# Two-batch attention and expert block: scores start on the first batch's q and k, the second batch's projections move into the score tiles, and the first batch's later layers are reordered

## The edit

- Prologue: the second batch's softmax, and its share of the first cross-attention, come behind the first batch's. The first scores wait for the first batch's q, k and one group of spread keys. 20 zero matmuls stand where 48 stood.
- Tiles: the values of the first batch and the transposes, q, k and v of the second are made at tiles 4 to 24. Three copies out of PSUM are on ScalarE and one (k) on VectorE.
- First batch's chain, tiles 72 to 125: the sums of squares come from `bn_stats` on VectorE in place of `Square` on ScalarE; GpSimd does an addition, two normalisations and the splitting and scaling of weights; the gate (a tanh of the difference of two logits in place of a softmax) and the top two are found inside the tiles.
- Behind the tiles: the two chosen experts have a semaphore each, and their weights are prepared by VectorE and GpSimd together.

The diff, cut:

```diff
+NATIVE = [(b, g) for b in range(B) for g in range(G)]
...
-PV_LAG = 2
-
-WARM = (2, 5, 0, 5, 0, 17, 19)
-
-VALUES_AT = 3
-
-ACT_AT = dict(squares=76, gelu_z=82, copy_xT1=94, relu_key=100, cross_exp=108, cross_prT=110, copy_xT2=120)
-DVE_AT = dict(scale_w2=49, halve_w1=58, copy_oT=72, norms=82, self_add=86, normalise1=94, softmax_in=105, softmax_out=111, cross_add=117, normalise2=120)
-PE_AT = dict(combine=76, transposes1=97, keys=100, cross_scores=105, cross_prT=114, cross_av=117, transposes2=122)
-POOL_AT = dict(norm_z=18, rstd1=20, rstd2=27)
-
-ACT_UNIT = dict(copy_oT=0, squares=0, gelu_z=2, copy_coefT0=2, copy_xT1=5, relu_key=5, cross_exp=6, cross_prT=6, copy_xT2=9, gate_exp=10, copy_coefT=14)
-PE_STEP = dict(values_b=0, combine=0, turn_coef0=4, transposes1=10, keys=11, cross_scores=12, cross_prT=15, cross_av=15, transposes2=19, gate_logits=20, turn_coef=27)
+TILES = J * QUADS
+
+WARM = (2, 3, 8, 7)
+
+PV_TICK = {q: J * q + 11 for q in range(QUADS)}
+PV_TICK.update({17: 85, 18: 86})
+PV_AT = {tick: q for q, tick in PV_TICK.items()}
+
+ACT_AT = dict(v0=1, copy_xT=5, take_q1=17, take_v1=22, gelu_z=81, copy_xT1=94, relu_key=97, cross_exp=103, cross_prT=106,
+              copy_xT2=118, gate_tanh=122)
+DVE_AT = dict(take_k1=14, spread1=24, halve_w1=36, copy_oT=72, z_stats0=77, z_stats1=78, z_small=79, ln1=87,
+              softmax_in=103, softmax_out=106, cross_add=111, ln2=112, halve_x3=120, gate_logit=122, gate_top=125)
+PE_AT = dict(values0=4, transposes=7, k1=14, q1=18, values1=23, combine=76, transposes1=96, keys=99, cross_scores=102,
+             cross_prT=109, cross_av=111, transposes2=120, gate_logits=122)
+POOL_AT = dict(halve_w1=9, scale_w2=11, norm_z=18, self_add=19, rstd1=21, rstd2=27, halve_x3=30)
+
+ACT_UNIT = dict(gelu_z=2, copy_coefT0=3, copy_xT1=5, relu_key=6, cross_exp=6, cross_prT=7, copy_xT2=11,
+                gate_tanh=11, copy_coefT=15)
+PE_STEP = dict(values_b=0, combine=0, turn_coef0=5, transposes1=11, keys=12, cross_scores=13, cross_prT=17, cross_av=18,
+               transposes2=23, gate_logits=23, turn_coef=31)
...
+            def normalise(kind, b):
+                pool.wait_ge(rstd_done[kind], b + 1)
+                for t in range(T):
+                    nc.gpsimd.tensor_scalar(xn[:, b, t], xr[:, b, t], mv[:, b, t, 0:1], rstd[:, b, t:t + 1],
+                                            ALU.subtract, ALU.mult).then_inc(xn_done[kind], 1)
...
+            def self_add(b):
+                pool.wait_ge(gelu_done, T * b + T)
+                nc.gpsimd.tensor_tensor(xr[:, b], xr[:, b], gz[:, b], ALU.add).then_inc(added, 1)
+
+            def halve_main():
+
+                pool.wait_ge(w1_cut, 1)
+                nc.gpsimd.tensor_copy(w1mh[:], keyT[:, 1])
+                nc.gpsimd.tensor_tensor(w1ml[:], w1[:, 0:H], keyT[:, 1], ALU.subtract).then_inc(w1_halved, 1)
+
+            def scale_main():
+
+                pool.wait_ge(gates_ready, 1)
+                pool.wait_ge(ld_w2, 32)
+                nc.gpsimd.tensor_scalar(w2_main[:], w2[:, 0:H], a_sb[:, 0:1], None, ALU.mult).then_inc(main_scaled, 1)
+
+            def halve_x3(b):
+
+                pool.wait_ge(x3_cut, b + 1)
+                nc.gpsimd.tensor_copy(x3h[:, b], keyT[:, b])
+                nc.gpsimd.tensor_tensor(x3l[:, b], x3T[:, b], keyT[:, b], ALU.subtract).then_inc(x3_halved, 1)
+
+            def choose(b, k):
+
+                pool.wait_ge(top_done, b + 1)
+                e = pool.value_load(top_i[0:1, b, k:k + 1], min_val=0, max_val=E - 1)
+                nc.gpsimd.tensor_copy(b1s[:, b, k], rest_sb[:, bass.ds(e * C + REST["b1"][0] + C, C)])
+                nc.gpsimd.tensor_tensor(w2s[:, b, k], w2[:, bass.ds(e * H + H, H)],
+                                        gate[:, b, k:k + 1].broadcast_to([P, H]), ALU.mult)
+                pool.wait_ge(w1e_cut, 2 * b + k + 1)
+                nc.gpsimd.tensor_copy(w1sh[:, b, k], spare[:, b, k])
+                nc.gpsimd.tensor_tensor(w1sl[:, b, k], w1[:, bass.ds(e * H + H, H)], spare[:, b, k],
+                                        ALU.subtract).then_inc(chosen[b][k], 1)
+
...
-            def take_qk(b):
-                for which, ready, src in ((1, k_mm, K_BANK), (0, q_mm, Q_BANK)):
-                    act.wait_ge(ready, b + 1)
-                    nc.scalar.activation(left[:, b, which], bank[src[b]][:], ACT.Copy,
-                                         scale=QK_SCALE[which]).then_inc(raw_done, 1)
+            def take_q(b):
+                act.wait_ge(q_mm, b + 1)
+                nc.scalar.activation(left[:, b, 0], bank[Q_BANK[b]][:], ACT.Copy, scale=QK_SCALE[0]).then_inc(q_done, 1)
+
+            def take_k(b):
+                act.wait_ge(k_mm, b + 1)
+                nc.scalar.activation(left[:, b, 1], bank[K_BANK[b]][:], ACT.Copy, scale=QK_SCALE[1]).then_inc(k_done, 1)
+
+            def take_v(b):
+                act.wait_ge(v_mm, b + 1)
+                nc.scalar.activation(v[:, b].rearrange("p t j c -> p (t j c)"), bank[V_BANK[b]][:],
+                                     ACT.Copy).then_inc(v_done, 1)
...
-            def squares(b):
-                act.wait_ge(z_mm, b + 1)
-                for half in range(2):
-                    nc.scalar.activation(sq[:, b, 4 * half:4 * half + 4].rearrange("p a d -> p (a d)"),
-                                         bank[Z_BANK[b][half]][:], ACT.Square).then_inc(sq_done, 1)
-
...
+            def gate_tanh(b):
+
+                act.wait_ge(lead_done, b + 1)
+                nc.scalar.activation(lead[:, b, 1:2], lead[:, b, 0:1], ACT.Tanh, scale=0.5).then_inc(tanh_done, 1)
...
-            for b in range(B):
                 cross_prT("cross0", b)
             copy_xT("self", 0)
-            take_qk(0)
-            copy_xT("self", 1)
-            take_qk(1)
-            for b in range(B):
-                act.wait_ge(v_mm, b + 1)
-                nc.scalar.activation(v[:, b].rearrange("p t j c -> p (t j c)"), bank[V_BANK[b]][:], ACT.Copy).then_inc(v_done, 1)
-
-
-            for i in range(QUADS * J):
+            take_k(0)
+            take_q(0)
+
+
+            for i in range(TILES):
                 tile_exp(i)
-                if i == ACT_AT["squares"]:
-                    squares(0)
+                if i == ACT_AT["v0"]:
+                    take_v(0)
+                if i == ACT_AT["copy_xT"]:
+                    copy_xT("self", 1)
+                if i == ACT_AT["take_q1"]:
+                    take_q(1)
+                if i == ACT_AT["take_v1"]:
+                    take_v(1)
...
-            gate_exp(0)
+                if i == ACT_AT["gate_tanh"]:
+                    gate_tanh(0)
-                if u == ACT_UNIT["copy_oT"]:
-                    act.wait_ge(pv_done, B * G * T)
-                    nc.scalar.activation(oT[:, 1], bank[OT_BANK[1]][:], ACT.Copy).then_inc(oT_done, 1)
-                if u == ACT_UNIT["squares"]:
-                    squares(1)
...
-            def prep_rest():
+            def prep_weights():
+
                 dve.wait_ge(ld_rest, 16)
+                for which, name in enumerate(("wq", "wk")):
+                    heads = rw(name).rearrange("p (d j g) -> p j d g", d=DH, j=J)
+                    last = nc.vector.tensor_copy(wqk[:, which].rearrange("p (j d g) -> p j d g", j=J, d=DH), heads)
+                last.then_inc(wqk_done, 1)
                 dve.wait_ge(key2_mm, 1)
                 link(nc.vector.tensor_scalar(key2[:], bank[5][:, 0:B * KV], rw("bx"), 0.0, ALU.add, ALU.max))
                 nc.vector.tensor_scalar(key2[:], key2[:], rw("dx"), None, ALU.mult).then_inc(key2_done, 1)
-                for which, name in enumerate(("wq", "wk")):
-                    heads = rw(name).rearrange("p (d j g) -> p j g d", d=DH, j=J)
-                    last = nc.vector.tensor_copy(wqk[:, which].rearrange("p (j g d) -> p j g d", j=J, g=G), heads)
-                last.then_inc(wqk_done, 1)
+            def prep_masks():
+
+                dve.wait_ge(const_done, 2)
+                link(nc.vector.tensor_copy(iota_f[:], iota_u[:]))
+                link(nc.vector.tensor_scalar(group_i[:], row_i[:], G - 1, None, ALU.bitwise_and))
+                link(nc.vector.tensor_copy(group_f[:], group_i[:]))
+                nc.vector.tensor_scalar(in_group[:], iota_f[:, 0:G], group_f[:, 0:1], None,
+                                        ALU.is_equal).then_inc(in_group_done, 1)
                 nc.vector.tensor_copy(wof[:, 0:D], rw("wo"))
                 dve.wait_ge(wof_mm, 1)
                 nc.vector.tensor_copy(wof[:, D:], bank[6][:, 0:D]).then_inc(prep_done, 1)
...
-            def spread_keys(b):
-
-                dve.wait_ge(raw_done, 2 * b + 1)
-                for g in range(G):
-                    nc.vector.tensor_scalar(kz[:, b, g], left[:, b, 1], in_group[:, g:g + 1], None,
-                                            ALU.mult).then_inc(kz_done, 1)
+            def spread_keys(n):
+
+                b, g = NATIVE[n]
+                dve.wait_ge(in_group_done, 1)
```

(318 more changed lines are left out.)

70 lines of the change are left out of this document (24 added, 46 removed).

## What the kernel has to compute

```python
x = x + L0_xattn(ln(x), ctx)      # softmax((ln(x) Wq' + bq)(ctx Wk' + bk)' / 32) ctx
x = x + L0_ffn(ln(x))             # self-attention, 16 heads of width 8, softmax over q:
#   scores = einsum('bqd,bkd->bkq', q, k) / sqrt(128); attn = softmax(scores, -1)
#   out = einsum('bkq,bkv->bqv', attn, v); z = l2norm(out @ Wo); z = l2norm(z @ Wff); gelu(z)
x = x + L1_xattn(ln(x), ctx)      # one linear + relu for both sides, softmax, times ctx
x = x + L1_ffn(ln(x))             # h = gelu(x @ W1 + b1) @ W2 + b2 for a main net and for the
#   2 of 8 experts that mean(x) picks per batch; a * main + (1 - a) * weighted experts
```

## The kernel as it stood

| what | value |
|---|---|
| median of three runs | 217.1 us |
| the profiled execution | 217.01 us, span 215.2 us |
| PE / ACT / DVE / POOL busy | 195.9 / 134.5 / 136.8 / 52.8 us |
| mean granted clock of TensorE | 0.937 of full speed |
| first and last tile's exponential start | 34.6 and 152.6 us |
| exponential of a tile on ACT, and reading its sum | 688 ns and 205 ns, each 128 times |
| extremum of a tile on DVE | 683 ns, 128 times |

### Its profile

How to read it: one execution, slowest core, us unless ns; L and a number is a source line. 1 busy time by engine, 2 the same in 40 slices (tenths; PEclk the granted TensorE clock), 3 DMA queues, 4 the chain that set the end, 5 groups by cost and what they waited for, 6 DMA issues and landing times.

```text
span 215.2 us, 2970 instructions
## 1 busy us (share of the span) xinstructions
PE 195.9 (91%) x970; PEld 94.4 (44%) x970; DVE 136.8 (64%) x359; ACT 134.5 (62%) x336; POOL 52.8 (25%) x85
## 2 busy tenths in 40 slices
PE   6998898999999999999599999979677798989993
PEld 2854363332223223242042333221265776869983
DVE  2698536757777989768965788782876324583001
ACT  3111245948889897888994977862857466654421
POOL 4701100424433442440462332262001101000000
PEclk9999999589999999999856999985999699999999
DMA  6799600000000000000000000000000000001001
GB/s 181 213 349 308 179 0 0 0 0 2 3 0 0 0 0 5 0 0 2 2 3 0 0 2 0 3 0 0 0 0 2 3 0 0 0 5 49 0 0 49
DMA packets 6081, 7.29 MB, mean 34 GB/s; under 512 B 553, under 2 KB 3506, under 8 KB 6066
## 3 DMA queue, kind: packets, MB, share of 16 engines
q1 hardware_dynamic: 6066, 7.11, 11.1%
HBM read 6.59 MB, written 0.52 MB: 33 GB/s over the span
## 4 chain that ended last, share of the span: by engine, by line
PE 74%; DVE 9%; ACT 7%; issue 5%; POOL 2%; DMA 1%; DVEq 1%; ACTq 0%; POOLq 0%
PE bank L779 29%; PE bank L791 13%; PE bank L860 10%; PE bank L718 6%; DVE neg_max L545 3%; PE bank L701 3%; PE bank L840 2%; PE bank L842 2%; PE bank L841 2%; PE bank L689 2%; ACT L373 1%; ACT ex L334 1%; PE bank L752 1%; DMA first_sb<-in_first 1%; PE bank L857 1%
## 5 line engine op out<-in xcount | busy, mean ns | idle before, releaser
L334 ACT ACTIVATE ex<-bank,neg_max 128x512 f32<-128x512 f32 x128 | 86.2, 688 | 25.6 <-DVE neg_max L545 25.2
L545 DVE TENSOR_REDUCE neg_max<-bank 128x1 f32<-128x512 f32 x128 | 80.3, 683 | 31.5 <-PE bank L779 31.5
L779 PE MATMUL bank<-early,kz 32*128 32x512 f32 x256 | 75.6, 715 | 1.3 <-ACT ex L334 1.3
L280 POOL TENSOR_TENSOR rsum<-sums,minus_one 128x4 f32<-128x4 f32 x31 | 31.3, 1010 | 71.5 <-ACT ex L334 71.5
L779 PEld LDWEIGHTS bank<-early,kz 32*128 32x128 f32 x256 | 26.0, 202 | 46.3 <-ACT ex L334 37.9
L791 PE MATMUL bank<-ex,vn 128*32 128x512 f32 x256 | 37.7, 667 | 1.9 <-POOL vn L282 1.9
L334 ACT ACTIVATION_READ_ACCUMULATOR ex<-bank,neg_max 128x1 f32 x128 | 26.2, 205 | 0.0
L373 ACT ACTIVATE hid<-bank,b1s 128x512 f32<-128x512 f32 x16 | 10.9, 687 | 12.7 <-PE bank L842 12.7
L791 PEld LDWEIGHTS bank<-ex,vn 128*32 128x32 f32 x256 | 5.3, 113 | 30.3 <-issue 22.5
L860 PE MATMUL bank<-early,hid 128*128 128x128 f32 x128 | 17.4, 280 | 0.9 <-ACT hid L373 0.9
L860 PEld LDWEIGHTS bank<-early,hid 128*128 128x128 f32 x128 | 16.1, 191 | 2.8 <-ACT hid L373 1.8
(11 more groups left out here) (147 smaller groups left out, 180.3 us busy)
## 6 DMA issues: line engine op xcount, KB each, us to landing
w<-in_w1e SPq DMA_DIRECT2D x1, 2048.0 KB, 10.7
xr<-in_x SPq DMA_DIRECT2D x2, 256.0 KB, 3.8
xT<-in_xt SPq DMA_DIRECT2D x2, 256.0 KB, 4.2
out<-xT SPq DMA_DIRECT2D x2, 256.0 KB, 2.3
rest_sb<-in_rest SPq DMA_DIRECT2D x1, 471.0 KB, 4.5
w<-in_w1m SPq DMA_DIRECT2D x1, 256.0 KB, 5.1
w<-in_w2m SPq DMA_DIRECT2D x1, 256.0 KB, 11.1
first_sb<-in_first SPq DMA_DIRECT2D x1, 161.0 KB, 2.2
```

The lines of the kernel that those rows point to most:

```text
L280: nc.gpsimd.tensor_tensor(rsum[:, a:z], sums[:, a:z], minus_one[:], ALU.pow).then_inc(rsum_done, 1)
L334: nc.scalar.activation(ex[:, i % NE], bank[SCORE_BANK[i % NSC]][:], ACT.Exp, bias=neg_max[:, i:i + 1], scale=-1.0, accum_out=sums[:, i:i + ...
L545: nc.vector.tensor_reduce(neg_max[:, i:i + 1], bank[SCORE_BANK[i % NSC]][:], AX.X, ALU.min).then_inc(max_done, 1)
L779: pe.matmul(bank[SCORE_BANK[i % NSC]][:], kz[rows, b, g, P * kt:P * kt + P], left[rows, b, 0], start=True, stop=True).then_inc(score_mm, 1)
```

## Forecast, written ahead of the run

The prediction took the kernel as bound differently in three stages: a serial chain before the first tile, full PE and busy ACT plus cross-engine waits in the tiles, VectorE behind them. 217 - 8 + 3 - 7 - 5 = 200 us, range 191 to 211.

## Measured

Change in run time: +3.9%.

The changed kernel takes 225.27 us (median of four runs, 224.16 to 227.02) against 217.11 us: slower, ratio 1.0387, 95% interval 1.0296 to 1.0479. The profiled execution took 225.32 us with a span of 223.5 us. Times of one kernel spread by some per cent with the time that its TensorE spent at half clock, so where medians don't separate two kernels, the rows of their traces are read instead.

The account below looks back on a forecast made before the run.

Parts of the forecast that it names:

- three savings: Forecast gains: 8 us before the first tile, 7 us in the tiles, 5 us behind the tiles.
- The head start of 8 us: Before the first tile: first exponential at about 26.5 us instead of 34.6, needing only first batch's q, k, one key spread.
- I charge 3 us: Inside the tiles: cost of the moved work, about 5 us of PE and 2.5 us of ACT, with little slack.
- 7 us saved: Tiles, 95 to 107 us: squares on VectorE cut about 12 lost us to a stall of about 5 us.
- 5 us less: Behind the tiles: 5 us saved by gating inside the tiles and half of the expert preparation on GpSimd.
- The slower side that I named: In the tiles: GpSimd delays values, exponentials stall, clock falls with fewer zero matmuls; about 220 us; chance of slower 0.06.

## Afterwards

### Why the prediction was wrong

The main cause: the change put other TensorE work inside quads, between score tiles that had run side by side on four strips of the array. Nine tiles then stood alone instead of four, and TensorE spent 51 us at half clock instead of 27. With every such piece moved by a tile or two onto a quad boundary, and the same instructions, the changed kernel went from 225.3 to 212.6 us, below the 217 us of the kernel before. The forecast of 200 us was missed even so: two of its three savings hardly came in this kernel either (tiles 72 to 92 took 25.9 us against 24.3, and the part behind the last tile 61.3 us against 62.6).

- **The head start of 8 us: right.** The first exponential starts at 26.3 us instead of 34.6. That a head start can be kept was shown by the kernel before without its last nineteen zero matmuls: first exponential 3.9 us earlier, tile 28 3.7 us earlier, 213.9 us.
- **"I charge 3 us" for the work moved into the tiles: wrong, it cost 8.5 us.** Tiles 0 to 28 took 32.0 us instead of 23.5. I priced the moved matmuls and copies by their own durations against the slack of the undisturbed stretch. But the values behind tile 4 and k and q behind tiles 14 and 18 stand inside quads, and a lone score tile costs 1.05 us at full clock and 2.00 us at half, as much as four (1.12 and 2.06 us). With these three inserts moved by one tile the stretch took 28.2 us (3.8 less) and the kernel 220.1 us. What is left, 4.7 us more than before, is the work itself, with half clock for 13.7 us instead of 6.8: it too is more than the 3 us, and with it more than half of the head start is gone. Half clock goes with all of this: 17.1 us of it in this stretch instead of 6.8. In three kernels with the same instructions up to tile 72 the stretch took 28.8, 32.0 and 36.1 us with 7, 17 and 24 us at half clock, about 0.43 us for each.
- **"7 us saved" at the statistics and the GELU: wrong, tiles 72 to 92 took 28.8 us instead of 24.3.** I took the squares from ScalarE as a gain and did not see that ScalarE had made them while it was waiting for the combining matmuls anyhow. The statistics on VectorE came between the extrema of tiles 77 to 79 just when the score tiles came back. ScalarE idled for 2.20 us behind the combining matmuls, much of which the kernel before has too (VectorE waits 2.28 us for TensorE there in both), and then for 0.61 and 1.65 us behind the statistics. TensorE waited in turn (0.74, 0.27 and 0.59 us), and the clock fell at 100.7 us instead of 106.3 and stayed at half for 17.1 us instead of 10.2. The values of quads 17 and 18, set at tiles 85 and 86, made two lone tiles of 2.00 us there; put back, tiles 76 to 88 took 2.5 us less. Statistics set two or three tiles later shortened them by another 3.9 us, but gave most of it back by tile 92. With everything on boundaries, and half clock for 10.2 us as in the kernel before, tiles 72 to 92 still took 25.9 us: the retimed chain then lost 1.6 us where 7 were to be won. No run put the squares alone back on ScalarE.
- **The end of the tiles was not in my sum: 3.9 us.** Transposes behind tile 120 and the gate's logits behind tile 122 again left lone tiles (146.40 and 151.98 us, 2.00 us each), and TensorE spent 13.7 us at half clock instead of 6.8. Here the loss goes with the clock: in the trace with only the inserts of the ramp moved, these lone tiles still stand, half clock lasts 6.8 us, and tiles 112 to 127 took 17.8 us, close to the 17.5 of the kernel before. With everything on boundaries they took 15.8 us, with no half clock at all.
- **"5 us less" behind the tiles: wrong, 0.7 us.** The gating did leave this stretch, and the second batch's sums of squares are ready 7.8 us after the last exponential starts, 3.2 us sooner than before (11.0). But the split of x for the second batch ends 34.6 us after that exponential, against 34.7 before (196.3 and 187.3 us). In between, the trace shows where the lead went: the addition behind the GELU waits 2.76 us for ScalarE instead of 1.52 and lasts 2.02 us instead of 1.07, and VectorE waits 4.06 us instead of 2.03 for the second cross-attention's last matmuls, which stand at steps 17 and 18 between the expert matmuls instead of 15. So an earlier link was paid for by later places in the lists of TensorE and ScalarE; that is read from the trace, and no run moved these places back.
- **The slower side that I named, GpSimd holding back the values and the clock falling, was half right.** The clock fell; GpSimd held back nothing of weight, for the changed kernel's page shows no idle time of PE before the values' matmuls (0.0 us). Nor are missing zero matmuls the cause: nine more in the idle time before the first tile left tile 28 where it was (58.6 us).

The split quads and the clock mostly come together in these runs, but two pairs of traces with the same time at half clock part them. Tiles 0 to 28 took 32.3 us with nine more zero matmuls ahead and the inserts inside quads, and 28.2 us with the three inserts on boundaries, each with 13.7 us at half clock: there the places alone are worth 4.1 us. Tiles 112 to 127, with 6.8 us at half clock in each, took 17.8 us in the changed kernel with its lone tiles there and 17.5 us in the kernel before: there the places are worth little. How much of the longer half clock the split quads themselves cause stays open.

Little of the change is left as a gain. The kernel before without nineteen zero matmuls reached tile 28 at 54.5 us, the changed kernel on boundaries at 54.2 us: what moving the projections added to the head start, the stretch behind it gave back to within 0.3 us.

### What to carry to other kernels

Where small matmuls share the array by strips, price an insert by what it does to the group it lands in: one tile alone costs as much as four, so inserts belong on group boundaries. Here one tile of shift for three inserts took 3.8 us out of a stretch of 32. Work moved off a chain into a loop is free only if the loop's bounding engine has slack there, at the clock it will have there; the pace of the undisturbed stretch says nothing of the ramp. And where the middle of a loop stalls on a chain over several engines, ask which engine is idle at that moment before moving a piece from it to another.

### What the runs showed of the hardware

- TensorE can count as busy and stay at half clock: in the changed kernel's windows of 26 to 43 us it is busy throughout, and the clock is at half:

```profile
26.00:43.00 17.00, 17.00 (x45) 5.94 (x44) 10.77 (x24) 10.90 (x30) 3.75 (x6) 0.51 0.01 1
```

The page "TensorE: Matmul & The Clock Gate" of the Trainium skill describes, under "A second HAM failure mode: psum-queue depth-cycling", a kernel whose pauses between groups of matmuls make the clock go up and down. This trace agrees in part: the falls at 100.7 and 145.1 us follow waits of TensorE for ScalarE between score tiles (0.74 and 0.27 us from 98.3 us on, 0.87 us before 143.02). The fall in the ramp does not need the wait before it (1.86 us before 24.48): with zero matmuls in its place the clock fell all the same, at 32.2 us.
- The same instructions up to tile 72, in three kernels, took 28.8 to 36.1 us for the first 28 tiles, with 7 to 24 us at half clock. Four runs of one kernel (the one with two quads' values back) lay between 217.9 and 228.0 us, so a single time of such a kernel can be off by 5 us.
- Normalising 128 x 512 values took 3.13 us in four instructions on GpSimd and 1.1 us on VectorE, and a power of 128 x 4 values 1.01 us on GpSimd.
